# A routed feed-forward block: expert rows gathered by a token list instead of scattered into a slots table

### What is the reference?

```python
# x: (16, 256, 256), float32: 4096 tokens of 256 values
x = x + attention(layernorm(x), ctx_1024, condB_tau, fside)      # 16 heads
xf = layernorm(x).reshape(4096, 256)
z = xf @ proj_w.T + proj_b                                       # 8 experts
probs = softmax(log(clip(sigmoid(z) + expert_bias, 1e-12)))
topk_w, topk_idx = top_k(probs, 2); topk_w /= clip(sum(topk_w), 1e-12)
# of all pairs (token, expert), each expert keeps its cap = 1280 heaviest
kept_w, kept_pair = top_k(where(pair goes to expert, pair_w, -inf), cap)
kept_tok = pair_tok[kept_pair]
xe = xf[kept_tok]                                                # (8, 1280, 256)
h  = gelu(xe @ fc1_w[e].T + fc1_b[e])                            # 512 wide
oe = h @ fc2_w[e].T + fc2_b[e]
y  = zeros(4096, 256).at[kept_tok].add(oe * kept_w)
sh = gelu(xf @ sh1_w.T + sh1_b) @ sh2_w.T + sh2_b                # shared, 1024 wide
x  = x + sh + y
```

### What was edited?

The normalised rows with their four extra values are written once, in order, to a table in DRAM (`rows`, with a row of zeros ahead of token 1). From each pair's slot number VectorE makes one-hot rows of its low 7 bits and of its tile, the second multiplied by the two parts of the token number; TensorE multiplies and sums them over all 64 columns of pairs, in eight groups of eight, which gives for each of 80 tiles a column of 128 token numbers. GpSimd gathers each tile of rows by its column with an indirect DMA into a ring of 40 tiles in SBUF (`xe`): 28 in the second block, the others in the third, before and between its scatter-adds. GpSimd makes the low parts of the shared network's hidden values up to the 52nd, before up to the 36th. The experts' bodies are written out in full in place of a loop. The zeroing of the slots table, the 64 scatters and the loads of chunks are gone.

```diff
@@ -62,6 +62,10 @@
 Z_TURN_SLOTS = {(B + 1, 3): 0}
 B2_EARLY = 4
 ROWS_A, ROWS_B = 11, EARLY * SUPER
+TILES = E_N * CAP // P
+XE_TILES = 40
+XE_EXPERTS = 4
+CHUNKS = [(0, 4), (4, 3), (7, 3)]
...
+    with ExitStack() as over:
+        xe = over.enter_context(nc.sbuf_tensor("xe", [P, XE_TILES, ROW], F32))
+    sb("rows_a", [P, ROWS_A, ROW])
+    q_f, k_f = sb("q_f", [P, 2, S]), sb("k_f", [P, 2, S])
+    q_hi, q_lo, k_hi, k_lo = (sb(n, [P, 2, S], F32R) for n in ("q_hi", "q_lo", "k_hi", "k_lo"))
+    xn = sb("xn", [P, TOK_TILES, D])
+    xnT_hi, xnT_lo = (sb(n, [P, DCH, S], F32R) for n in ("xnT_hi", "xnT_lo"))
     q_st = {n: sb(f"q_st{n}", [P, PAIRS, S], F32R) for n in (1, 2)}
...
 HALF_LIMIT = 65
 HALF_SUMS = (66, 69, 72)
-SLOT_TURN = 36
+LIST_GROUP = 8
+LIST_GROUPS = 2 * NT // LIST_GROUP
+HALF_LIST = [82 + 5 * n // 2 for n in range(LIST_GROUPS)]
+SLOT_TURN = 52
...
+def gather_tile(pool, dram, common, xe, t):
+
+    e = t // (CAP // P)
+    pool.indirect_dma_start(out=xe[:, t % XE_TILES, :], out_offset=None, in_=dram["rows"], in_offset=bass.IndirectOffsetOnAxis(ap=common["tok_of"][:, t:t + 1], axis=0),
+                            bounds_check=N_TOK, oob_is_err=False).then_inc(common["xe_in"][e % XE_EXPERTS], 16)
...
+            sp.dma_start(iota_f, dram["iota"].partition_broadcast(P)).then_inc(small_in, 16)
 
             sp.wait_ge(const, 2)
-            sp.dma_start(dram["slots"].rearrange("(p n) r -> p n r", p=P), zero_row[:, None, :].to_broadcast([P, E_N * CAP // P, ROW])).then_inc(zeroed, 16)
+            sp.dma_start(dram["rows"][0:1], zero_row[0:1, :]).then_inc(rows_out, 16)
+            sp.wait_ge(rows_ready, 1)
+            for first_tile, end, part in turn["rows"]:
+                sp.dma_start(dram["rows"][1 + first_tile * P:1 + end * P].rearrange("(t p) r -> p t r", p=P), part).then_inc(rows_out, 16)
...
-            sp.wait_ge(slots_ready, 2)
+            sp.wait_ge(listed_part, LIST_GROUPS)
             sp.dma_start(common["fc_raw"], dram["fcT"][0]).then_inc(common["fc_in"], 16)
-            with sp.Fori(5, NS - 1) as s:
+            with sp.Fori(5, NS) as s:
                 write_out(s)
-
-            sp.wait_ge(sent, 16 * 2 * NT)
-            sp.dma_start(common["xe0"], dram["slots"][0:4 * P].rearrange("(t p) r -> p t r", p=P)).then_inc(common["xe0_in"], 16)
-            write_out(NS - 1)
 
         @block.gpsimd
         def _(pool):
@@ -1203,14 +1223,10 @@
                     pool.wait_ge(h_act, HB * r + b + 1)
                     pool.tensor_tensor(h_parts[:, b, 1], h_f[:, b % 2], h_parts[:, b, 0].bitcast(F32), ALU.subtract).then_inc(h_ready, 1)
 
-            pool.wait_ge(rows_ready, 1)
-            pool.wait_ge(slots_ready, 2)
-            pool.wait_ge(zeroed, 16)
-            for t in range(NT):
-                for k in range(2):
-                    pool.indirect_dma_start(out=dram["slots"], out_offset=bass.IndirectOffsetOnAxis(ap=slot[:, k, t:t + 1], axis=0),
-                                            in_=row_of(turn, t), in_offset=None, bounds_check=E_N * CAP - 1, oob_is_err=False).then_inc(sent, 16)
-            pool.wait_ge(sent, 16 * 2 * NT)
+            pool.wait_ge(listed, 1)
+            pool.wait_ge(rows_out, 16 * (1 + len(turn["rows"])))
+            for t in range(ROWS_B):
+                gather_tile(pool, dram, common, turn["xe"], t)
...
             for k, pick in enumerate((first, second)):
                 link(dve.tensor_tensor(g1[:, :, :], g0[:, :, :], pick[:, :, :], ALU.mult))
-                link(dve.tensor_reduce(slot_f[:, :], over_experts(g1), AX_X, ALU.add))
-                dve.tensor_copy(slot[:, k], slot_f[:, :]).then_inc(slots_ready, 1)
+                link(dve.tensor_reduce(slot_f[:, k], over_experts(g1), AX_X, ALU.add))
+            link(dve.tensor_copy(slot_u[:, :], slot_f.rearrange("p k t -> p (k t)")))
+            dve.tensor_scalar(low_u[:, :], slot_u[:, :], P - 1, None, ALU.bitwise_and)
+            link(dve.tensor_scalar(high_u[:, :], slot_u[:, :], 7, None, ALU.logical_shift_right))
+            dve.tensor_copy(low_f, low_u[:, :])
+            link(dve.tensor_copy(high_f, high_u[:, :]))
+
+            drain(3)
+            for n in range(LIST_GROUPS):
+                if n >= 2:
+                    dve.wait_ge(listed_part, n - 1)
+                if n == 5:
+                    drain(4)
+                for q in range(LIST_GROUP):
+                    at = n * LIST_GROUP + q
+                    t = at % NT
+                    dve.tensor_scalar(hot_low[:, n % 2, q], iota[:, :], low_f[:, at:at + 1], None, ALU.is_equal)
+                    dve.tensor_scalar(hot_high[:, n % 2, q, 0], iota[:, 0:TILES], high_f[:, at:at + 1], token[:, 0:1], ALU.is_equal, ALU.mult)
+                    ins = dve.tensor_scalar(hot_high[:, n % 2, q, 1], iota[:, 0:TILES], high_f[:, at:at + 1], tile_f[:, t:t + 1], ALU.is_equal, ALU.mult)
+                ins.then_inc(hot, 1)
+            dve.wait_ge(listed_part, LIST_GROUPS)
+            link(dve.tensor_copy(list_f[:, :], bank_z[:, 0:TILES]))
+            link(dve.scalar_tensor_tensor(out=list_f[:, :], in0=bank_z[:, TILES:2 * TILES], scalar=float(P), in1=list_f[:, :], op0=ALU.mult, op1=ALU.add))
+            dve.tensor_copy(tok_of[:, :], list_f[:, :]).then_inc(listed, 1)
 
 
             dve.wait_ge(h_ready, SLOT_TURN)
-            drain(3)
+            drain(5)
             for g in range(SLOT_TURN, NS * JC):
...
+                if half in HALF_LIST:
+
+                    n = HALF_LIST.index(half)
+                    pe.wait_ge(hot, n + 1)
+                    for q in range(LIST_GROUP):
+                        ins = pe.matmul(bank_z[:, 0:2 * TILES], hot_low[:, n % 2, q], hot_high[:, n % 2, q].rearrange("p w k -> p (w k)"), start=(n == 0 and q == 0),
+                                        stop=(n == LIST_GROUPS - 1 and q == LIST_GROUP - 1), skip_group_check=True)
+                    ins.then_inc(listed_part, 1)
...
-            with eng.Fori(1, BODIES - 1) as k:
+        def rows_of(k, m):
+
+            first, tiles = BATCHES[m % CH]
+            at = (2 * k + m // CH) * TILES_E + first
+            return xe[:, at % XE_TILES:at % XE_TILES + tiles]
+
+        def rows_in(k, m):
+
+            e = 2 * k + m // CH
+            return common["xe_in"][e % XE_EXPERTS], 16 * TILES_E * (e // XE_EXPERTS + 1)
+
+        def bodies(body):
+            for k in range(BODIES):
                 body(k)
-            body(BODIES - 1)
...
-            def load_chunk(k, m):
-                e = 2 * k + m // CH
-                first, tiles = BATCHES[m % CH]
-                src = dram["slots"].rearrange("(e t p) r -> p (e t) r", e=E_N, p=P)[:, bass.ds(e * (CAP // P) + first, tiles)]
-                sp.dma_start(xe[m % 2][:, 0:tiles], src).then_inc(xe_in[m % 2], 16)
-
-
             load_weights(0, 0)
...
+            done = [ROWS_B]
+
+            def gather_through(end):
+
+                while done[0] < min(end, TILES):
+                    gather_tile(pool, dram, common, xe, done[0])
+                    done[0] += 1
+
+            gather_through(XE_TILES)
             pool.wait_ge(common["x_out"], 16 * NS)
 
             def body(k):
                 for m in range(BODY):
                     n = BODY * k + m
                     pool.wait_ge(y_ready, n + 1)
-                    pool.sem_inc(pool_past, 1)
                     for j in range(BATCHES[m % CH][1]):
 
                         pool.indirect_dma_start(out=dram["out"].rearrange("b s d -> (b s) d"), out_offset=bass.IndirectOffsetOnAxis(ap=tok[m % 3][:, j:j + 1], axis=0),
                                                 in_=y_w[m % 2][:, j, :], in_offset=None, bounds_check=N_TOK - 1, oob_is_err=False,
                                                 compute_op=ALU.add).then_inc(added[m % 2], 16)
+                    gather_through(XE_TILES + 5 * (n + 1) // 2)
                     if m % CH == CH - 1:
...
-                src = xe[m % 2]
+                src = rows_of(k, m)
                 PICKS = 4
-                dve.wait_ge(xe_in[m % 2], 16 * (chunks_before(k, m, m % 2) + 1))
+                dve.wait_ge(*rows_in(k, m))
...
-                pe.wait_ge(xe_in[m % 2], 16 * (chunks_before(k, m, m % 2) + 1))
+                pe.wait_ge(*rows_in(k, m))
+                rows = rows_of(k, m)
```

More of the change, by code:

```diff
@@ L107, in turned_piece @@
         return on.enter_context(nc.sbuf_tensor(name, [P, 2, half], F32R))
+    with ExitStack() as over:
[5 more added lines that the diff above has]
+    xnT_hi, xnT_lo = (sb(n, [P, DCH, S], F32R) for n in ("xnT_hi", "xnT_lo"))
     q_st = {n: sb(f"q_st{n}", [P, PAIRS, S], F32R) for n in (1, 2)}
     k_st = {n: sb(f"k_st{n}", [P, PAIRS, S], F32R) for n in (0, 1, 2)}
-    rows_a = sb("rows_a", [P, ROWS_A, ROW])
     with ExitStack() as over:
@@ L129, in turned_rows @@
         w2_raw = over.enter_context(nc.sbuf_tensor("w2_raw", [P, SH], F32))
[L130 to L136, removed]
     ctx_raw = sb("ctx_raw", [P, 2, DCH, S])
@@ L146, in turned_rows @@
```

(70 more changed lines are left out.)

### What does the profiler show before the change?

How to read it: one execution, slowest core, us unless ns; L and a number is a source line. 1 busy time by engine, 2 the same in 40 slices (tenths; PEclk the granted TensorE clock), 3 DMA queues, 4 the chain that set the end, 5 groups by cost and what they waited for, 6 DMA issues and landing times. The chain is left out here.

```text
span 870.9 us, 16838 instructions
## 1 busy us (share of the span) xinstructions
PE 770.4 (88%) x6084; PEld 650.0 (75%) x6084; DVE 569.2 (65%) x1307; ACT 472.8 (54%) x775; POOL 382.8 (44%) x346
## 2 busy tenths in 40 slices
PE   2779999999999988769999999973999999999993
PEld 2656777777777655558888889963989989989993
DVE  4666887888888787656867643332657757657662
ACT  4237777777777656535444334422655555655551
POOL 6543323343323233043444367771245545546545
PEclk9769999999999999979999999995999999999997
DMA  6998988899978711059310024224361553542211
GB/s 156 140 116 118 122 125 107 119 120 120 120 114 138 94 16 50 1 150 270 80 36 13 25 72 130 77 83 145 73 144 33 140 135 50 133 113 68 72 23 21
DMA packets 84038, 84.11 MB, mean 97 GB/s; under 512 B 14893, under 2 KB 80966, under 8 KB 82816
## 3 DMA queue, kind: packets, MB, share of 16 engines
q1 hardware_dynamic: 69376, 73.28, 44.7%
q0 software_dynamic: 14592, 9.88, 6.5%
HBM read 32.70 MB, written 33.88 MB: 76 GB/s over the span
## 5 line engine op out<-in xcount | busy, mean ns | idle before, releaser
L724 DVE TENSOR_REDUCE row_max<-bankM 128x4 f32<-128x1024 f32 x128 | 156.9, 1225 | 61.0 <-PE bankM L869 58.3
L1648 POOL DMA_INDIRECT out_dram<-y_w,tok x80 | 129.6, 1620 | 143.7 <-DVE y_w L1759 118.0
L616 ACT ACTIVATE probs<-bankS 128x1024 f32<-128x1024 f32 x120 | 123.3, 1027 | 78.8 <-PE bankS L896 78.7
L1689 ACT ACTIVATE e_h_hi<-e_bank_h,fc_b 128x384 fp32r<-128x384 f32 (+1 forms) x96 | 59.3, 618 | 105.1 <-PE e_bank_h L1791 105.0
L1450 PE MATMUL acc<-sh_hi,h_parts 128*128 128x256 f32 x512 | 103.8, 285 | 2.0 <-DVE h_parts L1413 2.0
L1769 DVE TENSOR_TENSOR e_h_lo<-e_h_f,e_h_hi 128x384 fp32r<-128x384 f32 (+1 forms) x96 | 56.9, 599 | 68.6 <-ACT e_h_f L1692 68.6
L1230 ACT ACTIVATE h_parts<-bank_t,sh_b 128x512 fp32r<-128x512 f32 x64 | 44.1, 689 | 100.4 <-PE bank_t L1422 96.9
L1836 PE MATMUL e_acc<-fc_hi,e_h_hi 128*128 128x256 f32 x320 | 91.9, 287 | 0.7 <-DVE e_h_lo L1769 0.7
L1836 PE MATMUL e_acc<-fc_lo,e_h_hi 128*128 128x256 f32 x320 | 89.3, 279 | 0.0
L1836 PE MATMUL e_acc<-fc_hi,e_h_lo 128*128 128x256 f32 x320 | 89.3, 279 | 0.0
L1450 PEld LDWEIGHTS acc<-sh_hi,h_parts 128*128 128x128 f32 x512 | 84.1, 191 | 4.6 <-DVE h_parts L1413 2.4
(11 more groups left out here) (283 smaller groups left out, 1935.6 us busy)
## 6 DMA issues: line engine op xcount, KB each, us to landing
slots_dram<-scratch SPq DMA_DIRECT2D x1, 10400.0 KB, 41.8
k_st<-k_hi SPq DMA_DIRECT2D x64, 128.0 KB
q_st<-q_hi SPq DMA_DIRECT2D x64, 128.0 KB, 4.3
scratch<-in_fcT_dram SPq DMA_DIRECT2D x8, 1024.0 KB, 4.9
x_res<-in_x_dram SPq DMA_DIRECT2D x16, 256.0 KB, 7.3
ctx_raw<-in_ctxT_dram SPq DMA_DIRECT2D x16, 256.0 KB, 7.3
k_st<-k_lo SPq DMA_DIRECT2D x32, 128.0 KB
q_st<-q_lo SPq DMA_DIRECT2D x32, 128.0 KB, 5.6
```

The costliest lines, as they stand in the source:

```text
L616: act.activation(probs[:, at:at + 2], bankS[:, :, :, :], ACT.Exp, scale=float(DK) ** -0.5).then_inc(exp_done, 1)
L724: dve.tensor_reduce(row_max[:, :, :, pair].rearrange("r c p -> r p c"), bankM[:, :, :, :], AX_X, ALU.max).then_inc(m_free, 1)
L1648: pool.indirect_dma_start(out=dram["out"].rearrange("b s d -> (b s) d"), out_offset=bass.IndirectOffsetOnAxis(ap=tok[m % 3][:, j:j + 1], a ...
L1689: act.activation(h_hi[b][:, 0:cols], bank_h[j % 2][:, 0:cols], ACT.Gelu, bias=b1[m // CH][:, j:j + 1])
```

### What were the times without the change?

| | us |
|---|---|
| median of 3 runs | 874.44 (873.58 to 875.11) |
| profiled execution, its time | 872.81 |
| its span | 870.9 |
| TensorE (PE) busy | 770.4, 88% of the span |
| VectorE (DVE) busy | 569.2, 65% |
| ScalarE (ACT) busy | 472.8, 54% |
| GpSimd (POOL) busy | 382.8, 44% |

### Did it help?

Run time went up by 0.92%.

With the change the kernel takes 883.57 us (median of 19 runs, 877.97 to 890.49); the kernel before takes 875.48 us (median of 19, 873.21 to 879.10). The ratio is 1.0092, 95% interval 1.0071 to 1.0112: slower by about 0.9%. The profiled execution has a span of 882.7 us, 11.8 us more than before.

The account below looks back on a forecast made before the run. TensorE was taken to set the pace, stopping only at the seam between shared network and experts. Terms of -3, -7.7 and -2 us, summed as about -12.5, gave 862 us, range 852 to 873.

Parts of the forecast that it names:

- an earlier start of the experts: Between shared network and experts: experts start near 596 us in place of 598.8, -3 us.
- no more waits for chunks: Expert stage: TensorE's six waits for chunks loaded from the slots table, 7.7 us in all, go.
- a better clock: Between shared network and experts: TensorE's shorter stop returns some of the low clock, an estimated -2 us.
- VectorE builds the one-hots beside them: Shared network: VectorE makes the one-hots beside TensorE's 64 added small matmuls; no duration given.
- the gathers at 545 to 582 us: Before the experts: GpSimd issues 28 gathers at about 1.27 us, 36 us, after its subtractions; TensorE ends near 589.
- GpSimd would no longer hold the seam: Between shared network and experts: last drain and store, 2 us, and 4.8 us to the exit hold it instead.
- The added matmuls: Shared network: 64 small TensorE matmuls at an estimated 0.12 us each add 7.5 us.
- GpSimd had room in the expert stage: Expert stage: 52 gathers, 66 us, fit beside 129.6 us of scatter-adds, as GpSimd idles 143.7 us.
- The way to 880 us: Gathers delay scatter-adds, weighted-row buffers free late, TensorE waits for one-hot groups: near 880 us; slower given 0.14.

### Why was the prediction wrong?

I forecast 862 us, faster, from three terms: an earlier start of the experts (-3 us), no more waits for chunks (-7.7), and a better clock (-2): 12.7 us, which I wrote as about 12.5. The kernel became slower, 883.6 us against 875.5. In the profiled executions the experts start 11.5 us later, their stage is 1.4 us shorter, and the end after the last scatter-add is 1.8 us longer, a part that no run explains: together, before rounding, the 11.8 us by which the span grew. The medians are only 8.1 us apart, as the execution profiled before lies 2.7 us below its median and the one after 0.9 us above.

**Main cause: VectorE takes 50 us for the one-hots, and GpSimd's gathers, behind which the experts stand, start late through them.** Before, 64 scatters began 1 us after the slot numbers were ready (503.2 us), and the experts began at 598.8. Now VectorE first makes 192 one-hot operations, 508.3 to 558.5 us; the list is ready at 560.1. TensorE waits for one-hots on the way and delivers the hidden pieces late, so GpSimd is free of its subtractions only at 566.2. It gathers until 606.9, and the experts start at 610.3. The step that failed was "VectorE builds the one-hots beside them", to which I gave no duration: at 0.58 us a column they cost 37 us on VectorE alone, one stretch of other work 2.5 us, and ten operations another microsecond each, held by a GpSimd subtraction. I had put the gathers at 545 to 582 us; they ran from 566 to 607, and took 40.5 us for the 36 that I gave them. With GpSimd setting to zero instead of subtracting (which leaves that part of the product out), VectorE was done with the one-hots 19 us earlier, 8.8 of them gained in the routing ahead of the one-hots and 10.3 in the one-hots, the list came 17.3 us earlier, the experts started at 591.9 and the kernel took 870.9 us. No run took the one-hots away; in that one 40 of their 50 us were left.

**TensorE stood still for the one-hots; what that alone cost is not shown.** The list matmuls stand at fixed places among the shared network's, at a denser pace than VectorE could keep, and TensorE waited 12.3 us there. Between the 42nd and the 52nd hidden piece 50.7 us passed, where it had been 28.1. With the list matmuls spread over a longer stretch the wait fell to 4.8 us and TensorE ended the shared network 11 us earlier, yet the kernel took 884.3 us: the last of the list matmuls now stood later and the list was ready at 567.3 instead of 560.1, so GpSimd's gathers still ended at 606 and TensorE idled 18.9 us at the seam. Letting GpSimd gather 20 tiles instead of 28 there as well gave 879.6 us. I had said that GpSimd would no longer hold the seam; it still did.

**The added matmuls cost less than I said.** I put 64 at 0.12 us, 7.5 us. A group of eight takes 0.53 us (521.08 to 521.61 in the timeline), so 64 take 4.3 us. The error was on the safe side.

**The waits for chunks went, and came back at the next place.** The 7.7 us did vanish. But at each chunk boundary VectorE splits the next rows, sends the last results, works out the next chunk's weights and token numbers, and only then makes the low hidden part that TensorE wants. That wait was 0.7 us before; after it is 5.6 us. The same work stood there before and took VectorE as long (171.3 us busy in the stage, before and after); I read it that TensorE used to arrive late from its wait for the chunk, which hid VectorE's lateness. The expert stage gained 1.4 us in place of 7.7. With the weights and token numbers worked out one piece later the wait was 0.4 us, the stage 6.7 us shorter and the kernel 876.6 us: the gain was there, behind a second wait. With that, the spread list matmuls and the 20 gathers together the kernel took 873.2 us, ratio 0.9990 (0.9973 to 1.0008): level with the kernel before.

**The clock gave nothing back.** I had put 2 us on the shorter stop. Before and after, the first 8 us of the experts run at a granted clock of 0.50 of full speed, which is the 1.2 GHz level, although TensorE had stood 8.6 us and not 17.2. And where TensorE waited for one-hots the clock fell too: 0.66 on average from 515 to 520 us, where it was 1.00 before.

**GpSimd had room in the expert stage, as forecast.** Its idle time ahead of the scatter-adds fell from 143.7 to 62.3 us, and VectorE waited 0.9 us for a scatter-add. The way to 880 us that I named had two parts; the late scatter-adds did not bind, the waiting for one-hot groups did occur.

### What carries over to other kernels?

An operation that replaces a transfer has to be costed on the engine that makes its operands, with its count: here 192 small VectorE operations took 50 us and the matmuls that they feed 4.3. Follow each product to the last engine that needs it; freeing an engine that does not end last only turns its wait into idle time at the next meeting point. An edit meant to free one engine can also put off what another waits for, so look at both after it. Before counting a removed wait as gain, look at which engine arrives next at that place, for its lateness may have been hidden by the wait.

### What did the runs show of the hardware?

A one-hot operation of VectorE that meets a GpSimd subtraction stands until that ends: 0.29 us became 1.32 beside a subtraction of 1.30 us, and with GpSimd only writing zeros (0.53 us each) none lasted over 0.73. The Trainium skill, "SBUF — State Buffer", section "SBUF: two separate sides", says that VectorE, in its modes that use both ports, and GpSimd share a pair of ports as an exclusive lock, which the one that starts first holds for the whole instruction. The trace agrees on the whole instruction: all ten held operations ended 0.03 to 0.05 us after the subtraction, as 512.78 against 512.74 us; whether they run in such a mode no row shows. On who starts first it settles nothing: five of the ten began 0.01 to 0.05 us ahead of the subtraction by their records and were held all the same.

The way out of a block followed the last transfer and not GpSimd's last instruction: in all six profiled executions with the change the experts started 1.7 to 2.2 us after the last DMA traffic. With 28 gathers the last one landed 2.8 to 3.1 us after its issue, and the experts began 3.3 to 3.6 us after GpSimd had ended it; with 20 gathers it landed after 7.3 and 7.8 us, and the experts began 7.4 and 7.9 us after. In the runs with 20 a 512 KB store of the output had been issued 2.5 us before that gather; whether it slowed the gather is not shown.
